# Decoder layer on eight cores: the five engines' order tables laid anew, one weight load moved

### What is the reference?

```python
def reference(x, ctx, ...):
    x = layernorm(x + attn(x))         # differential attention, 16 heads, two softmaxes a head
    x = layernorm(x + xattn(x, ctx))   # cross attention over channels, 16 heads of 16, biases
    return layernorm(x + ffn(x))       # ternary weights, 512 -> 2048 (up, gate) -> 512

# attn: q, k, v = x @ W*.T; p1, p2 = softmax(q1 k1 / 4), softmax(q2 k2 / 4)
#       a = p1 @ v - lambda * (p2 @ v); a = a * rsqrt(mean(a*a) + eps) * subln * (1 - LAMBDA_INIT); a @ Wo.T
# xattn: q = Wq x + bq, k = Wk c + bk, v = Wv c + bv (x, c as 256 channels x 512); softmax(q k / 4) v; Wo out + bo
# ffn: scale = mean(|W|) + 1e-8; Wt = clip(round(W / scale), -1, 1) * scale for all three
#      (silu(x Wu) * (x Wg)) @ Wd
```

### What was edited?

The tables of all five engines are written anew: the same steps, in another order. In SyncE's table `LWX` stands behind `LWO` and the first operand copies `OPS:0.1.0.1 OPS:0.1.0.0`, where it stood first; `LOADX` and many `WD` stand later. ScalarE's table puts `XS:0` before `W:0`; TensorE's interleaves the first `VVP` parts with the first `A` items. Nothing outside the tables is touched. Of the 219 lines of the diff, the head of each table, the two short tables whole, and the ends of TensorE's and VectorE's:

```diff
@@ ORDER_TEXT @@
     "pe": """
-        QKP:0.0.0-1 QKP:0.1.0-1 QKP:0.2.0-1 QKP:0.3.0-1 BT VVP:0.0.0 VVP:0.1.0 VVP:0.0.1 VVP:0.1.1 A:0.1.0-7 A:0.1.12
-        T:0.1.0-1 A:0.1.13-14 S:0.1.0.0-1 A:0.1.8 A:0.1.15 A:0.1.9 S:0.1.1.0-1 A:0.1.10-11 S:0.1.2.0-1 A:0.1.16
-        AV:0.1.0 T:0.1.2 A:0.1.17 S:0.1.3.0-1 A:0.1.18-20 QKP:1.0.0 A:0.1.21-22 S:0.1.4.0 A:0.1.23 S:0.1.4.1 S:0.1.5.0
-        AV:0.1.1 QKP:1.0.1 AV:0.1.2 S:0.1.5.1 S:0.1.6.0 T:0.1.3 A:0.1.24 AV:0.1.3 A:0.1.25 QKP:1.1.0 A:0.1.26 AV:0.1.4
-        QKP:1.1.1 A:0.1.27 S:0.1.6.1 S:0.1.7.0-1 A:0.1.28 AV:0.1.5 S:0.1.8.0 A:0.1.29-30 S:0.1.8.1 S:0.1.9.0
-        QKP:1.2.0-1 A:0.1.31 AV:0.1.6 S:0.1.9.1 S:0.1.10.0-1 T:0.1.4 A:1.1.0 S:0.1.11.0 A:1.1.1 AV:0.1.7 QKP:1.3.0
...
+        QKP:0.0.0-1 QKP:0.1.0-1 QKP:0.2.0 BT QKP:0.2.1 QKP:0.3.0-1 VVP:0.0.0 A:0.1.0 A:0.1.4 A:0.1.1 VVP:0.1.0
+        A:0.1.2 A:0.1.5 A:0.1.3 VVP:0.0.1 A:0.1.6-7 A:0.1.12 T:0.1.0 A:0.1.13-14 T:0.1.1 VVP:0.1.1 A:0.1.8
+        A:0.1.15 S:0.1.0.0 A:0.1.9 S:0.1.0.1 A:0.1.10 S:0.1.1.0 A:0.1.11 S:0.1.1.1 S:0.1.2.0 A:0.1.16-17
+        S:0.1.2.1 T:0.1.2 S:0.1.3.0 AV:0.1.0 A:0.1.18 S:0.1.3.1 A:0.1.19-21 QKP:1.0.0 S:0.1.4.0 QKP:1.0.1
+        AV:0.1.1 A:0.1.22 S:0.1.4.1 S:0.1.5.0 A:0.1.24 AV:0.1.2 A:0.1.25 S:0.1.5.1 A:0.1.23 S:0.1.6.0 A:0.1.26
+        QKP:1.1.0 T:0.1.3 A:0.1.27 AV:0.1.3 S:0.1.6.1 S:0.1.7.0 QKP:1.1.1 A:0.1.28 S:0.1.7.1 AV:0.1.4 S:0.1.8.0
+        A:0.1.29 S:0.1.8.1 S:0.1.9.0 AV:0.1.5 A:0.1.30-31 S:0.1.9.1 S:0.1.10.0 QKP:1.2.0 AV:0.1.6 S:0.1.10.1
+        QKP:1.2.1 T:0.1.4 A:1.1.0 AV:0.1.7 A:1.1.1-2 S:0.1.11.0-1 AV:0.1.8 A:1.1.3 QKP:1.3.0-1 S:0.1.12.0
...
     "act": """
-        W:0 XS:0 W:1-4 QK:0.0-2 CS:0 BS QK:0.3 W:5 VV:0.0-1 W:6 S:0.1.0.0-1 S:0.1.1.0 XS:1 S:0.1.1.1 S:0.1.2.0
-        AVE:0.1.0 S:0.1.2.1 S:0.1.3.0-1 WA:0-1 S:0.1.4.0-1 AVE:0.1.1 QK:1.0 AVE:0.1.2 S:0.1.5.0-1 S:0.1.6.0 AVE:0.1.3
-        WA:2-3 AVE:0.1.4 QK:1.1 S:0.1.6.1 S:0.1.7.0-1 S:0.1.8.0-1 AVE:0.1.5 WA:4 S:0.1.9.0 WA:5 QK:1.2 S:0.1.9.1
-        AVE:0.1.6-7 S:0.1.10.0-1 S:0.1.11.0-1 S:0.1.12.0-1 S:0.1.13.0 QK:1.3 S:0.1.13.1 AVE:0.1.8 WA:6-7 S:0.1.14.0
-        AVE:0.1.9 S:0.1.14.1 S:0.1.15.0 AVE:0.1.10 WA:8 VV:1.0 S:0.1.15.1 AVE:0.1.11 AT:0.0 AVE:0.1.12 WA:9-10
-        AVE:0.1.13 WA:11 VV:1.1 AVE:0.1.14 S:1.1.0.0-1 AVE:0.1.15 S:1.1.1.0-1 WA:12-13 K2:0.0 S:1.1.2.0-1 S:1.1.3.0-1
...
+        XS:0 W:0-3 QK:0.0-1 W:4 BS CS:0 QK:0.2-3 W:5-6 VV:0.0-1 XS:1 S:0.1.0.0-1 S:0.1.1.0-1 S:0.1.2.0-1
+        S:0.1.3.0-1 WA:0 AVE:0.1.0 WA:1 QK:1.0 AVE:0.1.1 S:0.1.4.0-1 S:0.1.5.0 AVE:0.1.2 WA:2 S:0.1.5.1 WA:3
+        AVE:0.1.3 S:0.1.6.0-1 S:0.1.7.0 QK:1.1 S:0.1.7.1 AVE:0.1.4 S:0.1.8.0-1 S:0.1.9.0 AVE:0.1.5 WA:4-5
+        S:0.1.9.1 AVE:0.1.6 S:0.1.10.0-1 QK:1.2 AVE:0.1.7 S:0.1.11.0-1 AVE:0.1.8 WA:6-7 QK:1.3 AVE:0.1.9
+        S:0.1.12.0-1 AVE:0.1.10 WA:8-9 AVE:0.1.11 S:0.1.13.0-1 S:0.1.14.0 VV:1.0 S:0.1.14.1 S:0.1.15.0
+        AVE:0.1.12 S:0.1.15.1 AT:0.0 WA:10 AVE:0.1.13 WA:11 S:1.1.0.0-1 S:1.1.1.0 VV:1.1 AVE:0.1.14 S:1.1.1.1
...
     "dve": """
-        W:0 XSL:0 W:1-4 QKL:0.0-3 BS A:0.1.0-7 T:0.1.0 A:0.1.12 T:0.1.1 VVL:0.0-1 A:0.1.13-14 LAM A:0.1.8 A:0.1.15
-        A:0.1.9-11 A:0.1.16 T:0.1.2 A:0.1.17-23 QKL:1.0 T:0.1.3 A:0.1.24-26 R1:0.0 R1M:0.0 A:0.1.27 QKL:1.1 R1B:0.0
-        A:0.1.28-31 QKL:1.2 T:0.1.4 A:1.1.0-1 R1:0.1 R1M:0.1 R1B:0.1 A:1.1.2-6 QKL:1.3 A:1.1.7-8 T:1.1.0 A:1.1.9-10
-        VVL:1.0 A:1.1.11-12 ATL:0.0 R1:0.2 A:1.1.13-15 R1M:0.2 R1B:0.2 VVL:1.1 T:1.1.1 R1:0.3 A:1.1.16-17 K2L:0.0
...
+        W:0 XSL:0 W:1-3 QKL:0.0-1 W:4 QKL:0.2-3 A:0.1.0 A:0.1.4 A:0.1.1 BS A:0.1.2 A:0.1.5 A:0.1.3 A:0.1.6-7
+        T:0.1.0 A:0.1.12-13 LAM A:0.1.14 VVL:0.0 T:0.1.1 A:0.1.8 A:0.1.15 VVL:0.1 A:0.1.9-11 A:0.1.16-17 T:0.1.2
+        A:0.1.18-22 A:0.1.24 QKL:1.0 A:0.1.25 A:0.1.23 A:0.1.26 T:0.1.3 A:0.1.27 R1:0.0 A:0.1.28 QKL:1.1 R1M:0.0
+        A:0.1.29-31 R1B:0.0 T:0.1.4 A:1.1.0 QKL:1.2 R1:0.1 R1M:0.1 A:1.1.1-4 QKL:1.3 R1B:0.1 A:1.1.5-8 R1:0.2
+        T:1.1.0 A:1.1.9-10 VVL:1.0 A:1.1.11-12 ATL:0.0 A:1.1.13 R1M:0.2 A:1.1.14-16 T:1.1.1 VVL:1.1 R1B:0.2
...
     "pool": """
-        CSL:0 W:5-6 SUB:0.1.0 XSL:1 SUB:0.1.1-9 R1B:0.0 SUB:0.1.10 R1N:0.0 SUB:0.1.11 R1B:0.1 SUB:0.1.12 R1N:0.1
-        SUB:0.1.13-15 SUB:1.1.0-1 R1B:0.2 R1N:0.2 R1B:0.3 SUB:1.1.2 R1N:0.3 SUB:1.1.3-5 LN1S:0.0 SUB:1.1.6 LN1S:0.1
-        R1B:1.0 R1N:1.0 SUB:1.1.7-8 VONES:0 SUB:1.1.9-15 R1B:1.1 R1N:1.1 R1B:1.2 R1N:1.2 R1B:1.3 R1N:1.3 LN1S:1.0-1
-        CSL:1 VONES:1 LN2S:0.0-1 LN2S:1.0-1 FV:0.0-1 FV:1.0-1
+        CSL:0 W:5-6 SUB:0.1.0 XSL:1 SUB:0.1.1-9 R1B:0.0 SUB:0.1.10-11 R1N:0.0 SUB:0.1.12 R1B:0.1 R1N:0.1
+        SUB:0.1.13-15 SUB:1.1.0-1 R1B:0.2 R1N:0.2 SUB:1.1.2 R1B:0.3 R1N:0.3 SUB:1.1.3-5 LN1S:0.0 SUB:1.1.6
+        LN1S:0.1 R1B:1.0 SUB:1.1.7-15 VONES:0 R1N:1.0 R1B:1.1 R1N:1.1 R1B:1.2 R1N:1.2 R1B:1.3 R1N:1.3 VONES:1
+        LN1S:1.0-1 CSL:1 LN2S:0.0-1 LN2S:1.0-1 FV:0.0-1 FV:1.0-1
     "sp": """
-        LWX XT:0 XC:0 LWO OPS:0.1.0.1 OPS:0.1.0.0 OPS:0.1.1.1 XT:1 OPS:0.1.1.0 T:0.1.0-1 WD:0-1 T:0.1.2 LOADX:0 WD:2-4
-        T:0.1.3 WD:5 OPS:1.1.0.1 OPS:1.1.0.0 LOADX:1 T:0.1.4 WD:6-11 OPS:1.1.1.1 T:1.1.0 OPS:1.1.1.0 WD:12-14 T:1.1.1
-        WD:15-22 T:1.1.2 WD:23-25 OPS:0.2.0.1 OPS:0.2.0.0 T:1.1.3 WD:26-27 XC:1 T:0.2.0 OPS:0.2.1.1 OPS:0.2.1.0
-        WD:28-31 T:0.2.1 WD:32-34 T:0.2.2 WD:35-36 OPS:1.2.0.1 OPS:1.2.0.0 T:0.2.3 T:1.2.0 OPS:1.2.1.1 OPS:1.2.1.0
-        WD:37-39 T:1.2.1 WD:40-43 T:1.2.2-3 WD:44-47 FN:0.0-1 FN:1.0-1
+        XT:0 XC:0 LWO OPS:0.1.0.1 OPS:0.1.0.0 LWX XT:1 OPS:0.1.1.1 OPS:0.1.1.0 T:0.1.0-1 WD:0-1 T:0.1.2 WD:2-5
+        T:0.1.3 WD:6-7 OPS:1.1.0.1 OPS:1.1.0.0 T:0.1.4 WD:8-12 T:1.1.0 LOADX:0 OPS:1.1.1.1 OPS:1.1.1.0 WD:13-15
+        T:1.1.1 WD:16-19 XC:1 WD:20-21 T:1.1.2 WD:22-23 OPS:0.2.0.1 WD:24-25 OPS:0.2.0.0 T:1.1.3 WD:26-27
+        OPS:0.2.1.1 T:0.2.0 WD:28-30 OPS:0.2.1.0 WD:31 LOADX:1 T:0.2.1 WD:32-34 T:0.2.2 WD:35-36 OPS:1.2.0.1
+        OPS:1.2.0.0 T:0.2.3 T:1.2.0 OPS:1.2.1.1 OPS:1.2.1.0 WD:37-40 T:1.2.1-2 WD:41-43 T:1.2.3 WD:44-47
+        FN:0.0-1 FN:1.0-1
...
     "pe": """
...
-        S:1.2.25.0-1 AV:1.2.21 AV:1.2.23 S:1.2.26.0 UGP:0.9.1 S:1.2.26.1 UGP:0.10.0-1 S:1.2.27.0-1 UGP:0.11.0
-        S:1.2.28.0 UGP:0.11.1 UGP:0.12.0 S:1.2.28.1 UGP:0.12.1 S:1.2.29.0-1 AV:1.2.25 AV:1.2.27 AV:1.2.29 S:1.2.30.0
-        XTP:1.1 S:1.2.30.1 XTP:1.2 S:1.2.31.0 UGP:0.13.0-1 S:1.2.31.1 UGP:0.14.0 AV:1.2.31 UGP:0.14.1 UGP:0.15.0
-        XTP:1.3 UGP:0.15.1 OTP:1.0-1 DN:0.0.0-1 OP2P:1.0-1 DN:0.0.2-3 DN:0.1.0 FTP:1.0-1 DN:0.1.1-2 UGP:1.0.0-1
-        UGP:1.1.0-1 UGP:1.2.0 DN:0.1.3 UGP:1.2.1 UGP:1.3.0-1 UGP:1.4.0-1 UGP:1.5.0-1 UGP:1.6.0-1 UGP:1.7.0-1
+        UGP:0.9.1 UGP:0.10.0-1 S:1.2.26.0-1 UGP:0.11.0 XTP:1.1 S:1.2.27.0-1 UGP:0.11.1 UGP:0.12.0 S:1.2.28.0
+        UGP:0.12.1 UGP:0.13.0 S:1.2.28.1 AV:1.2.25 S:1.2.29.0 AV:1.2.27 S:1.2.29.1 UGP:0.13.1 S:1.2.30.0-1
+        UGP:0.14.0 S:1.2.31.0 XTP:1.2 S:1.2.31.1 AV:1.2.29 AV:1.2.31 UGP:0.14.1 UGP:0.15.0 XTP:1.3 OTP:1.0
+        UGP:0.15.1 OTP:1.1 DN:0.0.0-2 OP2P:1.0-1 DN:0.0.3 DN:0.1.0 FTP:1.0 DN:0.1.1 FTP:1.1 DN:0.1.2 UGP:1.0.0-1
+        UGP:1.1.0 DN:0.1.3 UGP:1.1.1 UGP:1.2.0-1 UGP:1.3.0-1 UGP:1.4.0-1 UGP:1.5.0-1 UGP:1.6.0-1 UGP:1.7.0-1
...
     "dve": """
...
-        FTL:0.1 A:1.2.50-51 UG:0.0 A:1.2.52-53 UG:0.1 T:1.2.2 UG:0.2-3 A:1.2.54-57 UL:0.0 A:1.2.58 R2:1.0 A:1.2.59-62
-        UG:0.4 A:1.2.63 UL:0.1 UG:0.5 T:1.2.3 UG:0.6-7 UL:0.2-3 UG:0.8-10 R2:1.1-2 UL:0.4 UG:0.11-13 R2:1.3 OTL:1.0-1
-        UL:0.5 UG:0.14 LN2:1.0 UG:0.15 UL:0.6-7 LN2S:1.0 LN2:1.1 LN2S:1.1 LN2N:1.0-1 FTL:1.0 FV:0.0 FTL:1.1 FV:0.1
-        UG:1.0-3 UL:1.0 UG:1.4 UL:1.1 UG:1.5-7 UL:1.2 UG:1.8-9 UL:1.3-4 UG:1.10-13 FN:0.0-1 UL:1.5-6 UG:1.14-15 UL:1.7
-        FV:1.0-1 FN:1.0-1
+        LN2S:0.1 LN2N:0.0 A:1.2.38 LN2N:0.1 A:1.2.49-50 FTL:0.0 A:1.2.39-41 A:1.2.51 A:1.2.42 A:1.2.52
+        A:1.2.43-45 FTL:0.1 A:1.2.46-47 A:1.2.53 T:1.2.2 A:1.2.54-58 UG:0.0-1 A:1.2.59-61 UG:0.2 UL:0.0 UG:0.3
+        R2:1.0 A:1.2.62-63 UG:0.4-5 T:1.2.3 UL:0.1-2 UG:0.6-9 UL:0.3 UG:0.10-11 UL:0.4-5 R2:1.1-2 UG:0.12 R2:1.3
+        UG:0.13 OTL:1.0-1 UL:0.6 UG:0.14-15 UL:0.7 LN2:1.0 LN2S:1.0 LN2:1.1 LN2S:1.1 LN2N:1.0-1 FTL:1.0-1
+        FV:0.0-1 FN:0.0 UG:1.0-3 UL:1.0-1 UG:1.4-7 UL:1.2 UG:1.8-9 UL:1.3 UG:1.10 UL:1.4 UG:1.11 UL:1.5
+        UG:1.12-13 FN:0.1 UG:1.14-15 UL:1.6-7 FV:1.0-1 FN:1.0-1
```

More of the change, by code:

```diff
@@ L109 @@
-        A:1.2.60-62 UGP:0.5.1 AV:1.2.15 A:1.2.63 S:1.2.19.0-1 UGP:0.6.0-1 S:1.2.20.0-1 UGP:0.7.0-1 S:1.2.21.0 T:1.2.3
-        S:1.2.21.1 AV:1.2.17 AV:1.2.19 S:1.2.22.0-1 UGP:0.8.0 S:1.2.23.0-1 UGP:0.8.1 S:1.2.24.0-1 UGP:0.9.0
-        S:1.2.25.0-1 AV:1.2.21 AV:1.2.23 S:1.2.26.0 UGP:0.9.1 S:1.2.26.1 UGP:0.10.0-1 S:1.2.27.0-1 UGP:0.11.0
-        S:1.2.28.0 UGP:0.11.1 UGP:0.12.0 S:1.2.28.1 UGP:0.12.1 S:1.2.29.0-1 AV:1.2.25 AV:1.2.27 AV:1.2.29 S:1.2.30.0
-        XTP:1.1 S:1.2.30.1 XTP:1.2 S:1.2.31.0 UGP:0.13.0-1 S:1.2.31.1 UGP:0.14.0 AV:1.2.31 UGP:0.14.1 UGP:0.15.0
@@ new lines @@
+        A:1.1.4 S:0.1.12.1 AV:0.1.9 A:1.1.5-7 AV:0.1.10 VVP:1.0.0 A:1.1.8 AV:0.1.11 S:0.1.13.0 A:1.1.9
```

(14 more changed lines are left out.)

79 lines of the change are left out of this document (52 added, 27 removed).

### Where does the old version spend its time?

One profiled execution on the slowest core, in us unless ns is written; L12 is line 12 of the kernel. 1 busy time (PEld: TensorE's weight loads), 2 busy tenths in 40 slices (PEclk: granted clock), 3 DMA queues, 4 the chain that ended last, 5 costly groups with the idle time before them and its releaser, 6 DMA issues.

```text
span 353.6 us, 6600 instructions; the slowest of 8 cores (344.3 to 353.6 us)
## 1 busy us (share of the span) xinstructions
PE 316.7 (90%) x2496; PEld 184.6 (52%) x2496; DVE 247.3 (70%) x480; ACT 248.8 (70%) x435; POOL 124.0 (35%) x91
## 2 busy tenths in 40 slices
...
GB/s 162 282 271 143 103 156 264 157 318 279 205 261 254 152 74 5 264 61 119 60 167 43 1 121 208 180 1 2 2 60 120 59 3 0 3 0 2 59 2 59
DMA packets 17905, 41.42 MB, mean 117 GB/s; under 512 B 2897, under 2 KB 9042, under 8 KB 17490
## 3 DMA queue, kind: packets, MB, share of 16 engines
...
HBM read 33.59 MB, written 1.05 MB: 98 GB/s over the span
## 4 chain that ended last, share of the span: by engine, by line
PE 66%; DMA 11%; DVE 9%; ACT 8%; issue 3%; SPq 2%; POOLq 0%; POOL 0%; ACTq 0%; DVEq 0%
PE ps_v L736 8%; PE ps_f L598 8%; PE ps_a L691 7%; PE ps_s L716 7%; PE ps_s L799 7%; PE ps_a L799 6%; DMA area_prob<-in_wa 5%; PE ps_a L816 4%; PE ps_f L799 4%; ACT area_act L864 3%; PE ps_s L710 3%; ACT area_prob L948 3%; DVE mcol L1184 2%; PE ps_a L686 2%; PE ps_s L816 2%
## 5 line engine op out<-in xcount | busy, mean ns | idle before, releaser
L948 ACT ACTIVATE area_prob<-ps_s 128x512 f32<-128x512 f32 x192 | 104.4, 618 | 18.2 <-PE ps_s L716 12.0
L1184 DVE TENSOR_REDUCE mcol<-ps_a 128x1 f32<-128x512 f32 x128 | 81.1, 683 | 12.2 <-PE ps_a L691 12.1
L1018 POOL TENSOR_TENSOR area_prob<-area_prob 128x1024 f16<-128x1024 f32 x32 | 61.2, 1934 | 13.2 <-ACT area_prob L948 10.2
L1056 POOL TENSOR_TENSOR rstd<-var,small 128x1 f32<-128x1 f32 x8 | 5.4, 678 | 134.0 <-DVE var L1088 134.0
L691 PE MATMUL ps_a<-area_ops 127*128 127x512 f16 x128 | 43.5, 397 | 5.5 <-DVE mcol L1184 2.9
L1181 DVE TENSOR_REDUCE mcol<-ps_a 128x2 f32<-128x512 f32 x64 | 40.5, 681 | 5.5 <-PE ps_a L686 5.3
L716 PE MATMUL ps_s<-area_ops 128*128 128x512 f16 x128 | 41.9, 381 | 0.8 <-ACT area_prob L948 0.5
L691 PEld LDWEIGHTS ps_a<-area_ops 127*128 127x128 f16 x128 | 12.2, 99 | 29.1 <-DVE mcol L1184 18.0
L875 ACT ACTIVATE area_act<-area_act,small 128x1024 f32<-128x1024 f32 x24 | 27.2, 1175 | 0.0
L882 ACT ACTIVATE w<-area_act,round_col 128x1024 fp8e4<-128x1024 f32 x24 | 26.8, 1173 | 0.0
L864 ACT ACTIVATE area_act<-area_act 128x1024 f32<-128x1024 f32 x24 | 25.7, 1081 | 0.8 <-DMA area_act<-in_w_ffn 0.7
(11 more groups left out here) (219 smaller groups left out, 684.0 us busy)
## 6 DMA issues: line engine op xcount, KB each, us to landing
...
```

Source lines behind the costliest of these rows:

```text
L948: act.activation(prob32[t % N32][:, half * BANK:(half + 1) * BANK], bank(s), ACT.Exp, scale=SCALE)\
L1018: pool.tensor_tensor(prob_lo[t % NPL], prob32[t % N32], prob_hi[t % N32], ALU.subtract)\
L1184: dve.tensor_reduce(mcol[:, g, n:n + 1], bank_a(s), AX.X, ALU.max).then_inc(a_free.sem, 1)
```

### How long did it take before?

| what | value |
|---|---|
| time, median of 2 runs | 354.33 us (353.19 to 355.46) |
| profiled execution, its own time | 355.41 us |
| its span, slowest core (core 6) | 353.6 us (cores 344.3 to 353.6) |
| TensorE busy | 316.7 us (90%) |
| VectorE, ScalarE, GpSimd busy | 247.3, 248.8, 124.0 us |
| chain that ended last | PE 66%, DMA 11%, DVE 9%, ACT 8% |
| VectorE maxima (both forms) | 121.6 us, 0.68 us each |
| ScalarE exponentials | 104.4 us, 0.62 us each |

### Did it help?

New time over old: 1.0407, so slower.

The kernel after takes 368.99 us (median of 11 runs, 366.6 to 371.7) against 355.66 us before (10 runs on the same chips, 351.72 to 357.38): ratio 1.0407, 95% interval 1.0355 to 1.0458. It is slower by 13.3 us.

The account below looks back on a forecast made before the run. TensorE was taken to bound the running kernel and the input stream its head. The load's 3.6 us and the overlap's 2.7 us, about 6.3 us together with zero for the middle, led to 348.0 us, range 342.5 to 353.5.

Parts of the forecast that it names:

- the shuffles in the middle I put at zero: Middle of the kernel: exchanging places where three engines are near full frees one and blocks another; gain put at zero.
- The load's term, 3.6 us: Head: with cross attention's 1.05 MB load behind the output projection's, attention weights, x and TensorE's start come 3.6 us earlier.
- This reaches the end: Behind the head: everything is earlier by about 6.3 us and, as TensorE has little idle time later, stays so.
- The overlap of the value projection with the maxima, 2.7 us: Head: maxima start after one part of the value projection; full overlap would save 4.9 us, 2.7 us taken.
- The way to a slower kernel that the prediction named: Cross attention's late weights delay ScalarE, later FFN stages and misplacements add waits: about 358 us; slower by over 2%: 0.08.

### Why was the prediction wrong?

The prediction expected 348.0 us and a faster kernel; 368.99 us was measured.

**The main cause.** The kernel after is 13.3 us slower (355.66 to 368.99 us) because VectorE instructions with both inputs in SBUF are held while one of GpSimd's wide passes (its subtractions above all) runs, and the new order lets far more of them meet one: the excess over their own lengths is 14.3 us a core after and 2.2 before. With most of GpSimd's passes cut short in both orders the new one takes 359.2 us and the old one 357.8 (mean span of the cores 350.4 and 351.1 us); with the passes kept, but TensorE's wait for their results taken away, they take 367.7 and 357.1 us. So it is mainly the passes' running beside VectorE, not the lateness of what they make, nor the order in itself. The Trainium skill, "SBUF — State Buffer", section "SBUF: two separate sides", describes such a hold: VectorE and GpSimd share a pair of SBUF ports under an exclusive lock, taken by a VectorE instruction with two SBUF inputs against a GpSimd one that reads SBUF, and the loser blocks. For GpSimd's wide passes the trace agrees: 1 x 256 elements took 4.14 us beside a 4.06 us pass and 0.41 us without one, while all maxima, which read PSUM, stayed at 0.68 us. For GpSimd's power of 128 x 8 elements, which reads SBUF as well, it does not: of the 121 VectorE instructions with two SBUF inputs beside it none was held, though it took 1.6 to 2.1 us each time.

**The step that failed first: "the shuffles in the middle I put at zero".** The prediction reasoned that where three engines are near full an exchange of places frees one and blocks another. It looked at the busy times of VectorE and GpSimd apart and took each instruction's length as fixed. They were not: one product of 128 x 256 elements took 0.48 us in a gap of GpSimd and 2.00 us beside a pass. By the median of the cores the kernel fell back 7.6 us between the first exponential and cross attention's first one, where it had 9.8 us of held time a core for 2.2 before, and 1.3 us behind it.

**The load's term, 3.6 us, was nearly right in size and wrong in reach.** The prediction had the attention weights and x land 3.6 us earlier with cross attention's weights behind them, TensorE start as much earlier, and all of it reach the end. With the load moved alone, the first maxima began 3.9 us earlier by the median of the cores, but the kernel took 355.37 us, ratio 1.0043 with an interval that holds 1. On the core followed step by step the later load put cross attention's 4.05 us subtraction beside the product for lambda, which then took 3.98 us for 0.17. "This reaches the end" was the fault: what lay next on the path was an instruction whose length depends on what GpSimd does. In the full change TensorE started 3.1 us earlier by the median of the cores, but just 0.6 us on the slowest one, where x's and the first weights' halves were made one behind the other.

**The overlap of the value projection with the maxima, 2.7 us, came about, but did not last.** The first maximum was 5.6 us earlier in all (28.3 for 33.9 us), 2.5 us more than TensorE's start, and the eighth 3.2 us earlier. The gain was used up before the first exponential (0.3 us behind), with 4.5 us of held time a core up to there: on the slowest core 4.14 us for the bias, which takes 0.41 by itself, and 1.71 for lambda's product, which takes 0.17; on another 3.84 us for the last subtraction for lambda alone (0.16 by itself).

**The way to a slower kernel that the prediction named** (cross attention's weights late, ScalarE's passes over them ahead of the exponentials, 358 us) was not this one. On the slowest core ScalarE did wait 2.85 us for that load, but afterwards it stood idle 4.44 us for VectorE's lambda, so the load was not last. The side was named; the mechanism and 11 us of the size were missed.

**TensorE's clock.** The mean granted clock fell from 0.986 to 0.974 over the eight cores, and on the slowest core it was at its lower level, 1.2 GHz, for some us around 40, 97 and 155 us. Before the first of these TensorE had waited 3.4 us for VectorE, before the second 2.9 us for a DMA of the low halves that VectorE makes. With the passes cut short it was back at 0.990. Its share of the 13.3 us was not measured apart.
